# Mixing four experts' results for ten of 25 tiles on TensorE instead of VectorE, with earlier fetches and eight output stores

### What does this kernel compute?

```python
topk_s, topk_i = jax.lax.top_k(scores, TOP_K)
w = jax.nn.softmax(topk_s, axis=-1)
out = jnp.zeros_like(x)
for ei in range(NUM_EXPERTS):
    g = jnp.where(topk_i == ei, w, 0.0).sum(-1)
    hh = jax.nn.gelu(x @ W1[ei] + b1[ei], approximate=False)
    out = out + g[..., None] * (hh @ W2[ei] + b2[ei])
...
x = x + _L1_ffn_ref(_layernorm(x, axis=-1)[None], ...)[0]
```

### What was edited?

Turns 0, 1 and 2 (15 tiles) are still mixed on VectorE, in four calls of five tiles for turns 0 and 1, and in two groups of three and two tiles for turn 2. Tiles 15 to 24 (turns 3 and 4) are mixed on TensorE: ScalarE writes gate times identity (128 x 128) for each tile and expert, TensorE multiplies these with the results, which accumulates the four experts in PSUM, and VectorE adds PSUM to `X` two tiles at a time. The eight fetched results go to the rooms of `w1`, `G` and `hid` (in `ACC`) instead of the rooms of mixed results, so the fetches wait for the last reader of those tiles and not for the mixing. The output is stored in eight transfers instead of six.

```diff
-    back = {(0, 0): (2, (3, 0)), (0, 1): (3, (3, 1)), (0, 2): (4, (3, 2)), (1, 0): ("x3", (3, 3)), (1, 1): (6, (2, 2)),
-            (1, 2): ("x2", (2, 3)), (2, 0): (5, (4, 0)), (2, 1): (0, (4, 1))}
-    mixed = [(3, 0), (3, 1), (3, 2), (3, 3), (2, 2), (2, 3), (4, 0), (4, 1), (0, 3), (1, 3), (0, 0), (0, 1), (0, 2),
-             (1, 0), (1, 1), (1, 2), (2, 0), (2, 1), (4, 2), (4, 3)]
+    back = {(0, 0): ("w1", 0), (0, 1): ("w1", 1), (0, 2): ("w1", 2), (1, 2): ("G", 0),
+            (1, 0): ("hid", 0), (1, 1): ("hid", 1), (2, 0): ("hid", 2), (2, 1): ("hid", 3)}
+    by_tensor = [(t, t + 1) for t in range(3 * U, T, 2)]
+    banks = (0, 1, 2, 6, 7)
...
+        scales = f.sb("scales", [P, 2, KEXP, P])
...  (SyncE)
                 for q, who in enumerate(back):
-                    where, freed = back[who]
-                    sp.wait_ge(s_x, done[freed])
-                    sp.dma_start(place(where), stored(*who)).then_inc(s_ld[q], 16)
-                    if freed == (3, 3):
-                        store(3)
-                store(0)
-                store(1)
-                store(2)
-                sp.wait_ge(s_x, done[4, 3])
-                i = TURNS - 1
-                sp.dma_start(out[CW * i:(T - 1) * P, :].rearrange("(t p) d -> p t d", p=P), m.X[:, U * i:T - 1, :]).then_inc(s_out, 16)
+                    if who == (0, 0):
+                        sp.wait_ge(s_up, NU * FNBLK)
+                    if who == (1, 2):
+                        sp.wait_ge(s_gp, FNBLK)
+                    if who == (1, 0):
+                        sp.wait_ge(s_dn, NPAIR * (FNBLK - 1))
+                    if who == (2, 0):
+                        sp.wait_ge(s_dn, NPAIR * FNBLK)
+                    sp.dma_start(place(back[who]), stored(*who)).then_inc(s_ld[q], 16)
+                sp.wait_ge(s_x, KEXP * U)
+                store(0, U)
+                sp.wait_ge(s_add, 2)
+                store(3 * U, 3 * U + 4)
+                sp.wait_ge(s_x, KEXP * 2 * U)
+                store(U, 2 * U)
+                sp.wait_ge(s_x, KEXP * (2 * U + 3))
+                store(2 * U, 2 * U + 3)
+                sp.wait_ge(s_add, 4)
+                store(3 * U + 4, T - 2)
+                sp.wait_ge(s_x, KEXP * 3 * U)
+                store(2 * U + 3, 3 * U)
+                sp.wait_ge(s_add, len(by_tensor))
+                store(T - 2, T - 1)
                 sp.dma_start(out[(T - 1) * P:N, :], m.X[0:TAIL, T - 1, :]).then_inc(s_out, 16)
...  (ScalarE, after the last Exp)
+                act.wait_ge(s_gate, 1)
+                for k, t in enumerate(range(3 * U, T)):
+                    if k >= 2:
+                        act.wait_ge(s_pm, k - 1)
+                    for e in range(KEXP):
+                        act.activation(scales[:, k % 2, e, :], m.ident[:], ACT.Identity,
+                                       scale=m.gate[:, t, e:e + 1]).then_inc(s_scale, 1)
...  (VectorE, after the gates)
+                def add(p):
+                    lo, hi = by_tensor[p]
+                    v.wait_ge(s_pm, 2 * p + 2)
+                    v.tensor_tensor(m.X[:, lo:hi + 1, :], m.ps[:, banks[p], 0:2 * D].rearrange("p (t d) -> p t d", t=2),
+                                    m.X[:, lo:hi + 1, :], ALU.add).then_inc(s_add, 1)
+
                 for e in range(KEXP):
-                    mix(3, e)
-                mix(2, 2)
...
-                mix(4, 3)
+                    mix(0, U, e)
+                    if e == 0:
+                        for k in range(NPAIR):
+                            result(FNBLK - 1, k)
+                add(0)
+                mix(U, 2 * U, 0)
+                mix(U, 2 * U, 1)
+                add(1)
+                mix(U, 2 * U, 2)
+                mix(U, 2 * U, 3)
+                add(2)
+                for e in range(KEXP):
+                    mix(2 * U, 2 * U + 3, e)
+                add(3)
+                for e in range(KEXP):
+                    mix(2 * U + 3, 3 * U, e)
+                add(4)
...  (TensorE, after the last second layer)
+                pe.wait_ge(s_eb, FNBLK)
+                pe.wait_ge(s_h, NU * FNBLK + 2)
+                pe.wait_ge(s_fl, 2 * FNBLK)
+                for k, t in enumerate(range(3 * U, T)):
+                    p, half = divmod(k, 2)
+                    i, j = divmod(t, U)
+                    for e in range(KEXP):
+                        pe.wait_ge(s_scale, KEXP * k + e + 1)
+                        if t % U == 0 or k == 0:
+                            pe.wait_ge(s_y, NPAIR * (KEXP * i + e) + 2 * NPAIR)
+                        ins = pe.matmul(m.ps[:, banks[p], half * D:(half + 1) * D], scales[:, k % 2, e, :],
+                                        made(i, e)[:, j, :], start=(e == 0), stop=(e == KEXP - 1))
+                    ins.then_inc(s_pm, 1)
```

More of the change, by code:

```diff
@@ L2085, in last_stage @@
     kept = {(2, 2): 6, (3, 0): 2, (3, 1): 3, (3, 2): 4, (4, 0): 5, (4, 1): 0, (4, 2): 1}
-    back = {(0, 0): (2, (3, 0)), (0, 1): (3, (3, 1)), (0, 2): (4, (3, 2)), (1, 0): ("x3", (3, 3)), (1, 1): (6, (2, 2)),
-            (1, 2): ("x2", (2, 3)), (2, 0): (5, (4, 0)), (2, 1): (0, (4, 1))}
-    mixed = [(3, 0), (3, 1), (3, 2), (3, 3), (2, 2), (2, 3), (4, 0), (4, 1), (0, 3), (1, 3), (0, 0), (0, 1), (0, 2),
-             (1, 0), (1, 1), (1, 2), (2, 0), (2, 1), (4, 2), (4, 3)]
-    done = {who: U * (k + 1) for k, who in enumerate(mixed)}
+    back = {(0, 0): ("w1", 0), (0, 1): ("w1", 1), (0, 2): ("w1", 2), (1, 2): ("G", 0),
+            (1, 0): ("hid", 0), (1, 1): ("hid", 1), (2, 0): ("hid", 2), (2, 1): ("hid", 3)}
+    by_tensor = [(t, t + 1) for t in range(3 * U, T, 2)]
+    banks = (0, 1, 2, 6, 7)
     with Phase(nc, "la") as f:
@@ L2180, in last_stage @@
         s_x = f.sem("x")
+        s_gate = f.sem("gate")
+        s_scale = f.sem("scale")
+        s_pm = f.sem("pm")
+        s_add = f.sem("add")
         s_out = f.sem("out")
         def place(where):
-            if where in ("x2", "x3"):
-                return m.XT[:, int(where[1]), :, :].rearrange("p k n -> p (k n)").rearrange("p (u d) -> p u d", u=U)
-            return ys[:, where, :, :]
+            home, k = where
+            if home == "w1":
+                room = w1[:].rearrange("p e k n -> p (e k n)")
+            elif home == "G":
+                room = G[:].rearrange("p q j c -> p (q j c)")
+            else:
+                room = flat
+            return room[:, U * D * k:U * D * (k + 1)].rearrange("p (u d) -> p u d", u=U)
         def made(i, e):
@@ L2191, in made @@
             return ys[:, staged[i, e] if (i, e) in staged else kept[i, e], :, :]
-        def mixable(i, e):
-            return place(back[i, e][0]) if (i, e) in back else made(i, e)
         def stored(i, e):
@@ L2211, in broadcast, with store @@
                     sp.dma_start(rows[:, b % 2, :], m.frows[FB * b:FB * b + FB, :].rearrange("c n -> (c n)").partition_broadcast(P)).then_inc(s_rowsin[b % 2], 16)
-                def store(i):
-                    sp.wait_ge(s_x, max(done[i, e] for e in range(KEXP)))
-                    sp.dma_start(out[CW * i:CW * (i + 1), :].rearrange("(t p) d -> p t d", p=P), m.X[:, U * i:U * (i + 1), :]).then_inc(s_out, 16)
+                def store(lo, hi):
+                    sp.dma_start(out[P * lo:P * hi, :].rearrange("(t p) d -> p t d", p=P), m.X[:, lo:hi, :]).then_inc(s_out, 16)
                 broadcast(0)
@@ L2246, in _ @@
                     sp.wait_ge(s_ld[slot], 16)
-                sp.wait_ge(s_out, 16 * (TURNS + 1))
+                sp.wait_ge(s_out, 16 * 8)
             @block.gpsimd
@@ L2475, in _, with mix @@
                 step(v.tensor_tensor(m.gate[:], o1, o2, ALU.add))
-                def mix(i, e):
-                    at = done[i, e] - U
+                v.sem_inc(s_gate, 1)
+                def mix(lo, hi, e):
+                    i = lo // U
                     if (i, e) in back:
@@ L2482, in mix @@
                         v.wait_ge(s_y, NPAIR * (KEXP * i + e) + 2 * NPAIR)
[L2483 to L2488, removed]
-                                               in1=m.X[:, t, :], op0=ALU.mult, op1=ALU.add).then_inc(s_x, 1)
@@ L2491, in _ @@
-                for e in range(KEXP):
-                    mix(3, e)
-                mix(2, 2)
[L2494 to L2508, removed]
@@ L2509, in _ @@
-                mix(4, 3)
+                    y = place(back[i, e]) if (i, e) in back else made(i, e)
+                    for t in range(lo, hi):
+                        if e:
+                            v.wait_ge(s_x, KEXP * lo + (e - 1) * (hi - lo) + t - lo + 1)
+                        v.scalar_tensor_tensor(out=m.X[:, t, :], in0=y[:, t - U * i, :], scalar=m.gate[:, t, e:e + 1],
+                                               in1=m.X[:, t, :], op0=ALU.mult, op1=ALU.add).then_inc(s_x, 1)
```

### What did one profiled run look like?

How to read it: one execution, slowest core, us unless ns; L and a number is a source line. 1 busy time by engine, 2 the same in 40 slices (tenths; PEclk the granted TensorE clock), 3 DMA queues, 4 the chain that set the end, 5 groups by cost and what they waited for, 6 DMA issues and landing times. The chain is left out here.

```text
span 2987.8 us, 45169 instructions
## 1 busy us (share of the span) xinstructions
PE 2118.2 (71%) x9625; PEld 1653.8 (55%) x9626; DVE 1671.8 (56%) x5897; ACT 617.8 (21%) x2116; POOL 2088.1 (70%) x2168
## 2 busy tenths in 40 slices
PE   3767666178877759995567767647676767999992
PEld 1655545167666656764455555535555556777772
DVE  6554334744444443125766666676555566566668
ACT  2000000011111132222455555440000003222210
POOL 5777777477777767776777777657777773677770
PEclk9878888599999959997798888878888887999996
DMA  5333333443333332225444455334445543322113
GB/s 167 105 104 104 105 104 105 142 139 105 104 105 104 104 121 98 86 91 96 133 132 130 131 131 130 88 95 130 132 129 131 130 130 104 68 62 62 35 23 113
DMA packets 175303, 321.75 MB, mean 108 GB/s; under 512 B 47812, under 2 KB 116994, under 8 KB 174826
## 3 DMA queue, kind: packets, MB, share of 16 engines
q0 software_dynamic: 94816, 217.12, 28.0%
q1 hardware_dynamic: 75748, 95.53, 10.1%
q10 hardware_dynamic: 4646, 8.09, 0.9%
HBM read 286.59 MB, written 34.00 MB: 107 GB/s over the span
## 5 line engine op out<-in xcount | busy, mean ns | idle before, releaser
L487 POOL DMA_INDIRECT c_G<-support,src_t x784 | 752.8, 960 | 290.9 <-issue 238.4
L487 POOL DMA_INDIRECT t_G<-atable,src_t x784 | 754.6, 962 | 257.8 <-issue 238.4
L1113 PE MATMUL ps<-c_G,c_S 128*128 x1120 | 312.2, 445 | 139.4 <-SPq L471 90.2
L1241 PE MATMUL ps<-c_G,c_S 128*128 x1120 | 273.7, 398 | 163.8 <-DVE c_S L1202 69.3
L2258 POOL DMA_INDIRECT la_G<-gtable,last_lst x280 | 273.7, 978 | 142.3 <-issue 85.1
L1589 PE MATMUL ps<-t_G,t_S 128*128 x1120 | 322.1, 449 | 71.8 <-DVE t_S L1510 71.8
L1113 PEld LDWEIGHTS ps<-c_G,c_S 128*128 128x128 f32 x1120 | 248.6, 226 | 202.4 <-issue 159.4
L1589 PE MATMUL ps<-t_M,t_S 128*128 128x260 f32 x1120 | 329.5, 457 | 40.4 <-DVE t_M L1532 26.8
L1241 PEld LDWEIGHTS ps<-c_G,c_S 128*128 128x128 f32 x1120 | 214.2, 197 | 204.8 <-issue 175.3
L1010 POOL DMA_INDIRECT fsorted<-rec,put x256 | 254.6, 995 | 82.6 <-issue 79.5
L1589 PEld LDWEIGHTS ps<-t_G,t_S 128*128 128x128 f32 x1120 | 246.1, 226 | 119.6 <-issue 76.7
(11 more groups left out here) (387 smaller groups left out, 2864.3 us busy)
## 6 DMA issues: line engine op xcount, KB each, us to landing
t_rows<-drows SPq DMA_DIRECT2D x112, 224.0 KB, 3.3
ew<-in_L_ffn_w_dram SPq DMA_DIRECT2D x16, 1024.0 KB
c_G<-support,src_t POOLq DMA_INDIRECT x784, 2.8
t_G<-atable,src_t POOLq DMA_INDIRECT x784
la_rows<-frows SPq DMA_DIRECT2D x20, 448.0 KB, 3.7
support<-ACC SPq DMA_DIRECT2D x10, 640.0 KB, 5.5
ymix<-la_ys SPq DMA_DIRECT2D x8, 640.0 KB, 4.2
la_G<-gtable,last_lst POOLq DMA_INDIRECT x280
```

Of the source, the lines that this page charges most:

```text
L487: pool.indirect_dma_start(out=G[:, b % DEPTH, j, :], out_offset=None, in_=table[:, :], in_offset=bass.IndirectOffsetOnAxis(ap=m.src[:, b, ...
L1113: ins = pe.matmul(m.ps[:, p, 0:D], S[:, p, j, :], G[:, ds(b[p] % DEPTH, 1), j, :], start=(j == 0), stop=(j == B - 1))
L1241: ins = pe.matmul(m.ps[:, p, 0:D], S[:, p, j, :], G[:, ds(b % DEPTH, 1), j, :], start=(j == 0), stop=(j == B - 1))
```

### How fast was the old version?

| what | value |
|---|---|
| time, median of 3 runs | 2979.26 us (2979.09 to 2985.7) |
| the profiled execution's own time | 2990.2 us |
| its span in the profile | 2987.8 us |
| gates ready (end of VectorE L2475) | 2939.16 us from the start of the span |
| last mixing instruction ends | 2980.53 us |
| share of the span that is busy: PE, DVE, ACT, POOL | 71%, 56%, 21%, 70% |
| mean granted TensorE clock of the core | 0.865 |
| VectorE busy from 2940 to 2960 us, and from 2960 to 2980 us | 20.00 us, 19.96 us |
| TensorE, ScalarE busy from 2940 to 2980 us | 0 us, 0 us |

### What did the forecast say?

VectorE alone was taken to bound the stretch from gates to last mixing: 15.8 us leave it and 3.4 come back, 12.4 less, plus 1.3 at the end. That is 13.7 us less, giving 2965.5 us, between 2961 and 2971.

### Did it help?

New time over old: 0.9954, so close to no change.

The changed kernel takes 2969.03 us (median of five runs, 2959.92 to 2970.3) and the kernel before 2979.26 us in the same session (five runs, 2978.01 to 2985.7). The ratio is 0.9954, with a 95% interval of 0.9943 to 0.9964: 13.7 us less, between 10.7 and 17.0. The difference of the two medians is smaller, 10.2 us.

The account below looks back on a forecast made before the run.

Parts of the forecast that it names:

- The main cause: Gates to last mixing: VectorE alone sets the pace; 40 of 100 scaled additions leave it, 15.8 us at 0.396 us each.
- The price of it: Gates to last addition: 15.8 us off VectorE, 3.4 us added, 12.4 us less if nothing else ends later.
- the five additions: VectorE's new additions of 512 columns out of PSUM: 0.69 us each, 3.4 us for five.
- That the products keep up: Mixing on TensorE: about 2 us a tile with handoffs, all ten by 2961 us, against a last addition due at 2967.
- the forecast range of 12 to 18 us: TensorE's 40 products of 256 columns: 0.30 us each, or 0.45 allowed for a lower clock.
- The strongest way to be slower: ScalarE-TensorE handoffs through two buffers serialize to over 4.8 us a tile; kernel about 2986 us; chance of slower 0.03.
- The fetches: They leave the mixing's path: last two start at 2939.6 us, land 6.4 us later, are needed near 2959.
- The end: After the last store's issue: 5.5 us instead of 6.8, 1.3 us less; smaller last transfers queue behind 1.1 MB.
- The sum: Whole kernel: VectorE's 12.4 us and the end's 1.3 us make 13.7 us less.

### Why was the prediction right, and where a step was off?

The forecast was 2965.5 us with a range of 2961 to 2971; measured were 2969.03 us, a ratio of 0.9954 (0.9943 to 0.9964) to the kernel before. The mechanism held; two prices and one reason in it were off, as told below.

**The main cause.** VectorE alone set the time from the gates to the last mixing, and the change took 40 of its 100 scaled additions away and gave it five additions out of PSUM: the stretch fell from 41.37 to 28.53 us. With tiles 15 to 24 mixed on VectorE again, the new rooms and fetches kept and the output in seven stores, it was 41.36 us and the kernel took 2978.55 us (0.999 of before, 0.9981 to 1.0). With the products left out and the additions kept it stayed at 28.53.

**The price of it.** Forecast were 12.4 us less, measured 12.84. The step that was mis-sized is the five additions: 0.69 us is the length of one row, but the next instruction starts 0.60 to 0.61 us after it (at 2953.02 us after one at 2952.41), so five cost 3.0 us and not 3.4. By the Trainium skill, "VectorE: DVE Perf Modes", section "The TRN2 errata", an fp32 tensor_tensor addition of N columns takes (N+151)/0.96 ns, 691 ns for 512. The rows of 0.68 to 0.69 us agree in length, here with one input in PSUM.

**That the products keep up.** True, with 9 us to spare at the last addition and 4.7 us at the first: the last product ended 18.8 us after the gates, where 22 us were forecast. But the unit was misread. The forecast took 0.30 us for one product from a row of 24 instructions in 7.11 us. Those 24 are 12 products: 400 of them in the code stand as 800 instructions on the page, and the change's 40 as 80. A product cost 1.72 / 4 = 0.43 us at the granted clock of 1.00, so 40 took 17.3 us. The row of 7.11 us had also run in part at the lower clock: 3.6 us at a mean of 0.55, then 3.6 at 0.97. At 1.00, 24 such instructions had taken 5.42 us earlier in the kernel before:

```profile
2917.67 5.42 PE L2578 MATMUL ps<-last_w,ACC 128*128 128x256 f32 x24
```

So the forecast range of 12 to 18 us held by luck: its upper end, meant for a lower clock, is close to what the products cost at the upper one. The windows of the changed kernel, for TensorE (stretch, busy, instructions that touch it, granted clock, DMA share, GB/s), and its timeline cut to the first of them:

```profile
2928.00:2932.00 4.00, 4.00 (x11) 0.50 0.00 0
2933.00:2935.00 2.00, 2.00 (x11) 1.00 0.00 0
2940.00:2944.00 4.00, 4.00 (x20) 1.00 0.18 55
...
2927.56 4.90 PE L2608 MATMUL ps<-last_w,ACC 128*128 128x256 f32 x11
```

An instruction that reaches over an edge is counted too, so these counts give no price. By the starts in the trace one such instruction follows the other after 0.427 us at 0.50 (1.2 GHz) and after 0.216 at 1.00 (2.4 GHz). At 0.50 all through, an estimate from these is 80 x 0.427 = 34 us: the last product would end near 2969 us and the last addition, due at 2961.5, would come some 8 us later, which takes most of the 12.8 us back. TensorE had been busy without a gap since 2927.00, and its clock had risen between 2932 and 2933, just ahead of the products; in the kernel before, where it is idle after the second layer, the clock was 0.50 from 2944 us on. Whether it could have stayed low here was not tried.

**The strongest way to be slower,** handoffs between ScalarE and TensorE that add up to over 4.8 us for a tile, was far off. With every tile's scaled identities made only after the products of the tile before, a tile took 2.48 us and the last addition came no later (28.52 us after the gates).

**The fetches.** As forecast: VectorE waited for none of them, those of the last two rooms included, the first of which was issued 1.5 us after the gates (2935.22 us) and read from 2953 us on.

**The end.** Forecast 1.3 us less, measured 1.28 (7.25 to 5.97). The number was right and its reason, a small last transfer behind a backlog of 1.1 MB, only in part. Of those 1.1 MB, 0.9 had gone out by 2961.5 us, 0.7 us ahead of the end of the last addition; only a store of 256 KB, issued at 2961.64, was still ahead of the last two. With the output in six stores by turns the end was 8.66 us, since the store of 640 KB then ran into the last 512 KB. So the gain at the end came from storing most of the output earlier. And the larger part of what remained was not named in the forecast: the last tile's 53 rows take 2.3 us at 24 GB/s. Stored as 48 and 5 rows the end was 3.59 us.

**The sum and the scatter.** The terms add up to 14.1 us in the traces, forecast 13.7, and the ratio says 13.7 (10.7 to 17.0). With an interval of some 3 us to either side, the agreement to a tenth is luck. The difference of the two medians is only 10.2 us, for medians of five scatter: later medians of the kernel before were 2981.5, 2982.57 and 2983.17 us. Why the program ahead of the gates, where the two kernels differ only in the early fetches, moves by several microseconds from one execution to the next stays open; the traces show the first gather of the last stage between 2543.0 and 2552.3 us, and from there to the gates 385.5 to 389.2.

### What carries over to other kernels?

When one engine sets a stretch alone, count what leaves it and what comes back, by the time from start to start, and then give the helpers a deadline for each handoff: here the first addition left TensorE 4.7 us of slack and the last 9, so even handoffs without overlap cost nothing. Ask at which clock the helper will run: at 0.50 the last products here would have been late. Read the unit of a row before pricing with it: an fp32 product stood as two instructions. When work near the end gets faster, look at what is stored in its last microseconds as one burst, and at the shape of the very last transfer.

### What did the runs show of the hardware that was not expected?

- A store of 53 partitions of 1 KB each went at 24 GB/s, one packet of 1 KB every 42 ns, while stores of 128 partitions ran at some 345 GB/s; 48 and 5 partitions in two transfers cut 2.4 us. By the Trainium skill, "DMA: Bandwidth & Descriptors", section "Why a DMA increments its semaphore by 16 and not by 1", a transfer uses the largest number of engines up to 16 that divides the sizes of the slowest dimension (other than 1) on both of its sides, which is one for 53, 16 for 48 and five for 5. The traces agree: by the packets under 512 B there is one for the 53 rows, and there are 21 for 48 and 5 together.
- Between the last packet of data and the end of the span there are another 1.66 to 1.69 us in all eight traces, whatever was stored last.
- Two executions of the same program differed by 2.4 us between the first gather and the gates, and the chain that ended last ran through GpSimd in one and through TensorE in the other (12% of the span, where GpSimd had 9%), so the chain of one trace need not be that of the next.
